# Routing of finished node tiles moved into the attention's last steps, with narrower slot rows

**Profiler page.** The page is one execution under the profiler, slowest core; times in us unless marked ns, Lnnn a source line. Parts: engine busy times, 40 slices in busy tenths (PEclk is TensorE's granted clock), DMA queues, the critical chain, the costliest instruction groups (busy, mean ns, idle before and its releaser), DMA issues. The chain is left out here.

```text
span 3264.0 us, 46694 instructions
## 1 busy us (share of the span) xinstructions
PE 2459.5 (75%) x11793; PEld 1866.2 (57%) x11794; DVE 2032.3 (62%) x3696; ACT 805.1 (25%) x3192; POOL 1927.8 (59%) x1956
## 2 busy tenths in 40 slices
PE   4475666467787777777777777777777778699998
PEld 3332333356666666666666666666555668467665
DVE  4599888856666666666666666666666665234434
ACT  4365444211111111111111111111111133122222
POOL 1276556277777777777777777777777724111111
PEclk8798888788888888888888888888888855799999
DMA  9400000044444444444444444444333443231310
GB/s 271 137 1 1 1 0 1 7 110 109 111 109 111 109 111 109 111 111 110 111 109 111 109 111 109 111 109 108 106 106 106 105 136 121 78 112 66 113 65 8
DMA packets 138291, 305.42 MB, mean 94 GB/s; under 512 B 30205, under 2 KB 65551, under 8 KB 138104
## 3 DMA queue, kind: packets, MB, share of 16 engines
q0 software_dynamic: 82384, 224.79, 25.3%
q1 hardware_dynamic: 48828, 73.56, 7.2%
q10 hardware_dynamic: 7020, 6.40, 0.6%
HBM read 259.69 MB, written 49.89 MB: 95 GB/s over the span
## 5 line engine op out<-in xcount | busy, mean ns | idle before, releaser
L873 POOL DMA_INDIRECT e_rows<-node_table,e_index x1568 | 1485.4, 947 | 472.6 <-issue 435.0
L1073 PE MATMUL ps<-e_msgsb,e_hotsb 128*128 128x260 f32 x3904 | 1032.1, 423 | 2.2
L1073 PEld LDWEIGHTS ps<-e_msgsb,e_hotsb 128*128 128x128 f32 x3904 | 821.7, 217 | 158.6 <-DVE e_msgsb L939 20.3
L939 DVE TENSOR_TENSOR e_msgsb<-e_rows,ps 128x1024 f32<-128x1024 f32 x490 | 574.4, 1213 | 0.3 <-ACT ps L996 0.3
L918 DVE TENSOR_REDUCE e_vals<-ps 128x64 f32<-128x192 f32 x245 | 86.8, 354 | 623.4 <-SPq L847 617.0
L996 ACT ACTIVATE ps<-e_rawsb 128x32 f32<-128x32 f32 x245 | 49.3, 201 | 1618.3 <-DVE e_rawsb L926 1618.3
L1062 PE MATMUL ps<-src_parts,e_hottr 128*128 x1960 | 88.9, 176 | 434.4 <-ACT e_hottr L988 426.8
L1051 PE MATMUL ps<-ident,e_hotsb 128*128 128x128 f32 x1968 | 348.8, 335 | 27.3 <-DVE e_hotsb L907 17.5
L1062 PEld LDWEIGHTS ps<-src_parts,e_hottr 128*128 128x128 bf16 x1960 | 72.8, 98 | 512.7 <-issue 500.9
L907 DVE TENSOR_TENSOR e_hotsb<-iota,ps 128x1024 f32<-128x1024 f32 x247 | 301.5, 1221 | 8.5
L1469 POOL DMA_INDIRECT out_x<-xt_all x64 | 64.9, 1014 | 406.8 <-DVE xt_all L1587 406.8
(11 more groups left out here) (233 smaller groups left out, 3018.4 us busy)
## 6 DMA issues: line engine op xcount, KB each, us to landing
e_rows<-node_table,e_index POOLq DMA_INDIRECT x1568
expert_slots<-blank SPq DMA_DIRECT2D x1, 15677.0 KB
xt_all<-expert_slots SPq DMA_DIRECT2D x7, 1799.0 KB
w_a<-in_L_ffn_w SPq DMA_DIRECT2D x8, 1024.0 KB, 6.5
w_b<-in_L_ffn_w SPq DMA_DIRECT2D x8, 1024.0 KB, 11.0
node_table<-n_row SPq DMA_DIRECT2D x7, 910.0 KB, 4.7
e_xtile<-in_x ACTq DMA_DIRECT2D x48, 128.0 KB
acc<-in_x SPq DMA_DIRECT2D x6, 896.0 KB, 11.4
```

Of the source, the lines that this page charges most:

```text
L873: nc.gpsimd.indirect_dma_start(out=rows[:, at:at + ROW], out_offset=None, in_=m.table, in_offset=bass.IndirectOffsetOnAxis(ap=index[q][:, ...
L939: nc.vector.tensor_tensor(msg[:, buf, t, 0:D].rearrange("p t (h d) -> p t h d", h=HEADS), part[:, t, 0:D].rearrange("p t (h d) -> p t h d" ...
L1073: ins = nc.tensor.matmul(ps_out[buf][:, 0:ROW], hot[:, hot_buf, t * P:(t + 1) * P], msg[:, buf, t, :], start=t == 0, stop=t == GT - 1)
```

**Timings so far.**

| | value |
|---|---|
| median time | 3268.39 us |
| profiled execution, its time | 3265.66 us |
| profiled execution, its span | 3264.0 us |
| PE (TensorE matmul) busy | 2459.5 us (75%) |
| DVE (VectorE) busy | 2032.3 us (62%) |
| ACT (ScalarE) busy | 805.1 us (25%) |
| POOL (GpSimd) busy | 1927.8 us (59%) |
| HBM read, written | 259.69 MB, 49.89 MB |

**Task.**

```python
xn = _layernorm(x)
h = (xn @ W).reshape(n, 4, 64)                     # graph attention: 6250 nodes, 200000 edges
e = leaky(h_l[row] + h_r[col]); ex = exp(e - m[row])
msg = ex / (segment_sum(ex)[row] + 1e-16) * h[col]
x = x + segment_sum(msg, row) + mix(xn)            # mix: linear attention over the nodes
# mixture of 8 experts on layernorm(x)
logits = xl @ gate_w + gate_b; idx = argmax; prb = softmax at idx
pos = running count of idx in node order; kept = pos < C      # C = 977
buf[idx, pos] = xl                                 # (8, C, 256)
y = relu(buf @ w1 + b1) @ w2 + b2                  # 256 -> 1024 -> 256
x = x + nan_to_num(y[idx, pos] * prb * kept)
```

**Patch.** The sorted edges bound the step at which a tile is finished: tile b gets nothing after step 195 + b, so chunk g is settled after step 201 + 7g. The last 48 of the 244 steps are written out instead of looped, and from step 202 on each seven steps carry one chunk of the routing, spread over the steps of DVE, ACT and PE; the seventh chunk follows the last step. In these 48 steps the one-hots are made by eight instructions from a base in SBUF, as their PSUM bank now holds the gate's results. GpSimd scatters the slot rows after its last gather. A slot row is the tile's row of `acc` itself (260 values): the unnormalized sum, and in the four places of the denominators the weight, the node number and the mean and deviation in the form of a shift and a scale. The experts' stage normalizes on ACT ahead of its transposes. The expert weights and slot rows lie in `xt_all`, whose tiles are used up, and the weights of the first two experts are loaded in chunks four and five. The fill of the slots at the start shrinks with the rows.

```diff
-SLOT_W, SLOT_NODE = 2 * D, 2 * D + 1
-SLOT = 2 * D + 2
+
+SLOT_W, SLOT_NODE, SLOT_SHIFT, SLOT_RSTD = range(D, D + HEADS)
+SLOT = ROW
...
+APART = NT * PASS
+SETTLED = GROUPS - 1 + CT - 1
+assert APART <= SETTLED and SETTLED + 1 + CT * (CH - 1) == STEPS
...
+            def scatter(g):
+                pool.wait_ge(place_ok, g + 1)
+                for t in range(g * CT, (g + 1) * CT):
+                    nc.gpsimd.indirect_dma_start(
+                        out=slots, out_offset=bass.IndirectOffsetOnAxis(ap=idx[:, t:t + 1], axis=0),
+                        in_=m.acc[:, t * ROW:(t + 1) * ROW], in_offset=None, bounds_check=EXPERTS * CAP - 1,
+                        oob_is_err=False).then_inc(sent, 16)
+
+            for g in range(CH):
+                scatter(g)
+            pool.wait_ge(sent, 16 * NT)
...
+            def one_hot_apart(n, b, i, buf):
+
+                dve.wait_ge(hot_ok, done(n - 1))
+                nc.vector.tensor_scalar(rel_apart[:, :], m.src_of[:, ds(i * GT, GT)], tile_base[:, ds(b, 1)], None,
+                                        ALU.subtract).then_inc(rel_ok, 1)
+                dve.wait_ge(rel_ok, done(n) + 1)
+                dve.wait_ge(summed, done(n - HOTS))
+                for t in range(GT):
+                    last = nc.vector.tensor_scalar(hot[:, buf, t * P:(t + 1) * P], m.iota[:, :],
+                                                   rel_apart[:, t:t + 1], None, ALU.is_equal)
+                last.then_inc(hot_ok, 1)
...
+            def finish_sums(g, n):
+
+                dve.wait_ge(taken, done(n))
+                acc = sums_of(g)
+                heads = acc[:, :, 0:D].rearrange("p t (h d) -> p t h d", h=HEADS)
+                then(nc.vector.tensor_scalar(den[:, :, :], acc[:, :, D:ROW], 1e-37, None, ALU.max))
+                then(nc.vector.reciprocal(den[:, :, :], den[:, :, :]))
+                then(nc.vector.tensor_tensor(heads, heads, den[:, :, :].unsqueeze(3).to_broadcast([P, CT, HEADS, HD]),
+                                             ALU.mult))
+                then(nc.vector.tensor_tensor(acc[:, :, 0:D], acc[:, :, 0:D],
+                                             m.xt_all[:, g * CT * D:(g + 1) * CT * D].rearrange("p (t c) -> p t c", c=D),
+                                             ALU.add))
+                for t in range(CT):
+                    last = nc.vector.bn_stats(stats[:, t, :], acc[:, t, 0:D])
+                then(last)
+                for t in range(CT):
+                    last = nc.vector.bn_aggr(mv[:, t, :], stats[:, t, :])
+                then(last)
+                nc.vector.tensor_copy(acc.bitcast(I32)[:, :, SLOT_NODE], m.node[:, g * CT:(g + 1) * CT])
+                nc.vector.tensor_scalar(var[:, :], mv[:, :, 1], EPS, None, ALU.add).then_inc(var_ok, 1)
+
+            def scale_rows(g):
+                acc = sums_of(g)
+                dve.wait_ge(std_ok, g + 1)
+                then(nc.vector.reciprocal(acc[:, :, SLOT_RSTD], std[:, :]))
+                nc.vector.scalar_tensor_tensor(out=acc[:, :, SLOT_SHIFT], in0=mv[:, :, 0], scalar=-1.0,
+                                               in1=acc[:, :, SLOT_RSTD], op0=ALU.mult, op1=ALU.mult).then_inc(sum_ok, 1)
+
...
+            with dve.Fori(0, APART // PASS) as g:
                 for k in range(PASS):
-                    n = g * PASS + k
-                    word = dve.value_load(m.plan[0:1, ds(n, 1)], min_val=0,
-                                          max_val=(1 << GROUP_NEXT) * (GROUPS + AHEAD))
-                    part = rows_of(word >> GROUP_NEXT)
-                    logits(n + 1, part)
-                    take(n - 1, tile(word, TILE_BEFORE), (k + 1) % 2)
-                    b = tile(word, TILE_AHEAD)
-                    i = nc.s_assert_within(n + 3 - b, 0, GROUPS + AHEAD,
-                                           skip_runtime_bounds_check_because="each tile before took a step more "
-                                           "than it ended groups")
-                    one_hot(n + 3, b, i, (k + 3) % HOTS)
-                    messages(n + 1, part, (k + 1) % 2)
+                    step(g * PASS + k, k, one_hot)
+            for n in range(APART, STEPS):
+                step(n, n % PASS, one_hot_apart)
+                g, since = divmod(n - SETTLED - 1, CT)
+                if since == 0 and 1 <= g <= CH:
+                    picks(g - 1)
+                if since == 0 and 0 <= g < CH:
+                    finish_sums(g, n - 1)
+                if since == 1 and 0 <= g < CH:
+                    scale_rows(g)
+                if since == 1 and 1 <= g <= CH:
+                    places(g - 1)
             take(STEPS - 1, dve.value_load(m.tile_at[0:1, STEPS:STEPS + 1], min_val=0, max_val=NT), (STEPS - 1) % 2)
+            finish_sums(CH - 1, STEPS - 1)
+            picks(CH - 2)
+            scale_rows(CH - 1)
+            places(CH - 2)
+            picks(CH - 1)
+            places(CH - 1)
...
+            def normalize(g, p):
+                act.wait_ge(sum_ok, g + 1)
+
+                if g * PAIRS + p >= 2:
+                    act.wait_ge(xt_ok, g * PAIRS + p - 1)
+                for t in pair_of(p):
+                    row = sums_of(g)[:, t, :]
+                    last = nc.scalar.activation(xn[p % 2][:, t % 2, :], row[:, 0:D], ACT.Identity,
+                                                bias=row[:, SLOT_SHIFT:SLOT_SHIFT + 1],
+                                                scale=row[:, SLOT_RSTD:SLOT_RSTD + 1])
+                last.then_inc(xn_ok, 1)
+
+            def take_xt(g, p):
+                act.wait_ge(xt_ok, g * PAIRS + p + 1)
+
+                w = len(pair_of(p)) * D
+                nc.scalar.activation(xts[p % 2][:, :, :].rearrange("p t c -> p (t c)")[:, 0:w], ps_xt[:, 0:w],
+                                     ACT.Copy).then_inc(xts_ok, 1)
+
...
+            for n in range(APART, STEPS):
+                exponentials(n + 1, (n + 1) % 2)
+                back(n + 2)
+                g, since = divmod(n - SETTLED - 1, CT)
+                if since == 1 and 1 <= g <= CH:
+                    gate_exp(g - 1)
+                if g < 0 or g >= CH:
+                    continue
+                if since == 0:
+                    deviations(g)
+                if since == 1:
+                    normalize(g, 0)
+                    normalize(g, 1)
+                if 2 <= since < 2 + PAIRS:
+                    take_xt(g, since - 2)
+                    if since < PAIRS:
+                        normalize(g, since)
+                if since == 2:
+                    store_sums(g)
+
+                if since == 3 and g in EARLY:
+                    load_expert(act, m, w1, w2, EARLY.index(g), EARLY.index(g), early)
+            deviations(CH - 1)
+            normalize(CH - 1, 0)
+            normalize(CH - 1, 1)
+            store_sums(CH - 1)
+            gate_exp(CH - 2)
+            for p in range(PAIRS):
+                take_xt(CH - 1, p)
+                if p + 2 < PAIRS:
+                    normalize(CH - 1, p + 2)
+            gate_exp(CH - 1)
...
+            pe.wait_ge(g_in, 32)
+            for n in range(APART, STEPS):
+                look_up(n + 1, tile_of(n + 1))
+                turn(n + 2, (n + 2) % HOTS)
+                sums(n, n % HOTS, n % 2)
+                g, since = divmod(n - SETTLED - 1, CT)
+                if since == 1 and 1 <= g <= CH:
+                    count(g - 1)
+                if g < 0 or g >= CH:
+                    continue
+                if 3 <= since < 3 + PAIRS:
+                    gate(g, since - 3)
+                if 2 <= since < 2 + PAIRS:
+                    turn_rows(g, since - 2)
+            turn_rows(CH - 1, 0)
+            count(CH - 2)
+            for p in range(PAIRS):
+                gate(CH - 1, p)
+                if p + 1 < PAIRS:
+                    turn_rows(CH - 1, p + 1)
+            count(CH - 1)
...
+            def normalize(e, q, j):
+                n = size(j)
+
+                act.wait_ge(turned, e * ST + (PRIME + j - 1))
+                act.sem_inc(m.held, 1)
+                row = rows[q][0:n, j, :]
+                nc.scalar.activation(xn[j % 2][0:n, :], row[:, 0:D], ACT.Identity,
+                                     bias=row[:, SLOT_SHIFT:SLOT_SHIFT + 1],
+                                     scale=row[:, SLOT_RSTD:SLOT_RSTD + 1]).then_inc(normal, 1)
...
+                if turn_next:
+                    act.wait_ge(loaded[1 - q], (pair + q) * 64 + 64)
+                    act.sem_inc(m.held, 1)
+                    normalize(e + 1, 1 - q, 0)
+                for j in range(ST):
+                    n = size(j)
+                    if turn_next and j + 1 < ST:
+                        normalize(e + 1, 1 - q, j + 1)
+                    act.wait_ge(biased, e * ST + (PRIME + j + 1))
```

(95 more changed lines are left out.)

355 lines of the change are left out of this document (102 added, 253 removed).

**Outcome.** Run time went down by 3.4%.

The changed kernel took 3157.74 us (median of 4 runs, 3155.79 to 3159.76) against 3268.45 us for the kernel before (4 runs): a ratio of 0.9664, 95% interval 0.965 to 0.9679, faster. The profiled spans are 3158.1 and 3264.0 us, 105.9 us apart.

The account below looks back on a forecast made before the run. Gathers were taken to pace the attention, with about 167 us of latency-bound routing standing alone after it. Sum: 3268 - 111 (routing overlapped) + 40 (slower steps) - 7 (smaller slot rows) = 3190 us, range 3150 to 3235.

Parts of the forecast that it names:

- The end of the routing: After the last attention step: only scatters and the last chunk's hidden chain remain, the stage ending near 2680 instead of 2791, 111 us gained.
- The filling of the slots, called hidden: At the kernel's start: filling the slots was taken as hidden, so its shrinking was given no gain in the sum.
- The charge of 40 us on the steps: Last 42 attention steps: added routing work brings DVE and PE near saturation, waiting for each other; 40 us charged.
- the ring of four groups: Attention steps: the four-group ring was said to smooth only part of the waits between DVE and PE; no separate size.
- The experts, forecast 7 us shorter: Experts' stage: slot rows of half the size shorten the first load and a few waits by about 7 us.
- The forecast way to the other side: Last 42 steps: coupled DVE, ACT and PE waits cost over 3 us each, delaying gathers; about 3285 us; slower given 0.05.

**Why the prediction was right in its direction and range, and where it missed.**

The main cause of the 110.7 us is that six of the seven chunks of the routing no longer stand between the attention and the experts. From the last attention matmul to the first expert matmul it took 178.1 us before and 71.5 after. With the routing put behind the steps and everything else of the change kept, the kernel took 3299.42 us (one run), 141.7 us more than the changed kernel. Part of that is that the new routing is slower than the old when it stands alone, 235.8 us from the last attention matmul to the first expert matmul against 178.1, so the gain of the overlap against the kernel before is the 106.6 us between 178.1 and 71.5.

**The end of the routing: right within 4 us.** It was said that after the last gather scatters would remain, about 70 us of them, with the last chunk's chain of some 40 us hidden beside them, worth 111 us. Measured: 49 scatters from 2598.4 to 2667 us, the last chunk's chain from 2617.6 to 2657.7 us, and 106.6 us gained including the shorter first load. The chain was not wholly hidden: GpSimd waited 4.0 us for its places before the last seven scatters.

**The filling of the slots, called hidden: wrong, and the largest error.** The stage before the sort became 35 us shorter: the sort's first exchange moved from 166.5 to 131.5 us. A small DMA behind the fill of 16.1 MB (15677 KB by the profile) stood in SyncE's queue for 54.12 us, with the first write of the node table behind it, and the stage's row buffers (two, for seven chunks) came free only when such a write had landed, the first at 102.2 us; with half the width the small DMA stood 25.46 us and the buffer came free at 67.2 us. Nearly the old number of bytes written again to a spare tensor cost 20.2 us. That left 14 us open. Rows of 2056 instead of 2032 bytes for those bytes cost another 9.4 us of the stage (one run), as they were written at 270 and not 351 GB/s; 4.5 us stay open. The step of the prediction took the fill for background work without looking at what was queued behind it; GpSimd's 117.9 us of waiting for node_table writes were in the trace of before. The Trainium skill (DMA: Bandwidth & Descriptors, section How a descriptor splits into AXI transactions) says that a descriptor that starts at a multiple of 256 bytes is cut into transactions of 256 bytes plus a left-over one. For a row that starts so, 2056 bytes make nine and 2032 make eight, an estimate from that page of 12% more time for a row; at the rates measured here a row took 31% longer, so the direction agrees and the size is not explained by it.

**The charge of 40 us on the steps: right in sign, too large, and for the wrong reason.** It was argued that VectorE and TensorE would come near saturation and wait for each other. The steps lost 18.9 us between first and last gather, 24.6 to the last attention matmul. VectorE was indeed busy 281.4 of 343 us there, but that load was not what slowed the gathers. Each chunk has two VectorE operations of 2.02 us, 128x1792 values each, whose operands both lie in SBUF; a gather that GpSimd issues under one of them takes 1.75 to 2.74 us instead of 0.95, and there were eleven such. With one operand of each in PSUM (the mixer's part and the input are then left out of the sums, the operations last as long and are as many), the longest gather was 1295 ns and first to last took 1966.7 us, against 1965.8 in the kernel before; the kernel took 3141.5 us. So for the gathers the ring of four groups took up the unevenness of the steps. From the last gather to the last attention matmul it still took 17.1 us, against 13.0 before and 13.7 with the routing put behind the steps: 3 to 4 us that may be the load on VectorE and TensorE, which no run separated. The 18.9 us are the high end: three other kernels with the same attention code lost 13.5 to 14.2 us. The Trainium skill (SBUF — State Buffer, section Who interferes with whom) says that a VectorE instruction with two SBUF inputs contends with a GpSimd instruction that reads SBUF, since its second input comes through an interface that the two share. These traces agree: a gather took 0.95 us without such an instruction beside it, and with one it ended 0.8 us after that instruction's own end. The cost was there before as well: in the old routing ten of 49 scatters took 1.85 to 2.71 us, and the prediction read the mean of 1217 ns as the price of a scatter, whose median was 985 ns.

**The experts, forecast 7 us shorter: wrong in sign.** They took 11.4 us more. The first load of rows did fall, from 7.66 to 3.98 us, and is counted with the end of the routing. Among the experts half as wide rows saved nothing that could be seen, while the normalization, now on ScalarE ahead of TensorE's transposes, came after the sixteen activations of each expert and left TensorE idle for 9.3 us in all, 1.3 us at each of seven changes. With it moved before the last four activations that waiting was gone, the experts took 459.9 us, as before the change (459.4), and the kernel 3144.0 us.

The sum of the prediction, 3190 us, was 32 us too high: 35 for the fill and 15 for the steps, against 18 for the experts and 4 for the end of the routing, and 5 us that lie between the medians (110.7 us apart) and the profiled spans (105.9). That the range of 3150 to 3235 us held the time is in part luck: with the experts 7 us shorter, as forecast, it would have been about 3139 us, and they erred in the other direction from the fill and the steps. The forecast way to the other side, steps slowed by 3 us each with the gathers delayed, did not come: the gathers lost 0.45 us for each of the 42 steps, and not by coupled waits.

**What to carry to other kernels.**

A stage of small dependent operations can be hidden beside a stage that one engine paces, even if the others look nearly full: with VectorE 82% busy the gathers lost up to 19 us here, none of it to that load, and a ring of four prefetched groups absorbed steps of uneven length. Before a large DMA is called hidden, look at what stands behind it in the same issuing queue, and at which buffer that work would free. When work is put beside GpSimd's indirect DMAs, look at each VectorE operation with two SBUF operands, and give one of them a PSUM operand where that is free.

**What the runs showed of the hardware that was not expected.**

- GpSimd's issue of an indirect DMA that begins under a VectorE tensor_tensor with two SBUF operands (2.02 us) is held until that operation has ended: 0.95 us became up to 2.78 us, ending about 0.8 us after the VectorE operation. With one operand in PSUM and the same duration no gather took over 1.30 us. A copy on GpSimd within SBUF was held too, 1.63 us instead of 0.22.
- Writing zeros to HBM ran at 351 GB/s with rows of 2032 bytes and at 263 to 270 GB/s with rows of 2056 bytes. Whether the bytes over 2048 or the alignment of the rows do it was not tried. The 351 and the 270 come from two kernels that differ in the length of these rows alone, the 263 to 267 from the kernel before.
- A DMA of 8 KB stood 25 us at issue behind one of 8.1 MB on the same queue, and one of 16 KB stood 54 us behind 16.1 MB; the writes queued after it were issued only then.
